# GpSimd issues the gathers of all eight experts ahead of the sends of their results

**Profile.** One profiled execution on the slowest core, in us unless ns is written; L12 is line 12 of the kernel. 1 busy time (PEld: TensorE's weight loads), 2 busy tenths in 40 slices (PEclk: granted clock), 3 DMA queues, 4 the chain that ended last, 5 costly groups with the idle time before them and its releaser, 6 DMA issues.

```text
span 2667.3 us, 83688 instructions
## 1 busy us (share of the span) xinstructions
PE 2260.8 (85%) x36384; PEld 1564.6 (59%) x36480; DVE 1934.9 (73%) x4266; ACT 1274.1 (48%) x2313; POOL 1169.3 (44%) x864
## 2 busy tenths in 40 slices
PE   6959787345899989998999999998999999879775
PEld 3537544233566756666666666666666666645554
DVE  4552354766899878988898889898888889555612
ACT  2323233432565655555655565655656565333221
POOL 1026400002575655655565656565556555300074
PEclk9869888667899999999999999999999999888778
DMA  7101200000111121102111211111101111120012
GB/s 243 57 17 37 54 2 1 0 0 16 30 34 30 34 62 42 30 22 59 42 30 34 63 34 38 34 56 41 38 19 36 28 42 30 50 82 6 13 32 74
DMA packets 62627, 106.28 MB, mean 40 GB/s; under 512 B 12154, under 2 KB 47391, under 8 KB 55734
## 3 DMA queue, kind: packets, MB, share of 16 engines
q1 hardware_dynamic: 57142, 92.66, 12.5%
q0 software_dynamic: 5120, 8.27, 1.5%
HBM read 41.90 MB, written 13.21 MB: 21 GB/s over the span
## 4 chain that ended last, share of the span: by engine, by line
PE 59%; DVE 15%; POOL 10%; issue 10%; ACT 3%; DMA 3%; SPq 1%; POOLq 0%; DVEq 0%; ACTq 0%
PE ps L1932 9%; PE ps L2035 5%; PE ps L2014 5%; PE ps L1953 4%; POOL mem L2650 4%; PE ps L1976 4%; PE ps L1941 3%; PE ps L2094 2%; PE ps L2080 2%; PE ps L1991 2%; PE ps L2071 2%; POOL mem L2663 2%; PE ps L557 2%; DMA mem<-mem 2%; PE ps L1005 2%
## 5 line engine op out<-in xcount | busy, mean ns | idle before, releaser
L2650 POOL TENSOR_TENSOR mem<-mem 128x512 f32<-128x512 f32 x384 | 572.4, 1497 | 603.1 <-DVE mem L2209 586.1
L1932 PE MATMUL ps<-mem 128*128 128x512 f32 x768 | 394.9, 617 | 4.1 <-DVE mem L2209 1.5
L2489 ACT ACTIVATE mem<-ps 128x512 f32<-128x512 f32 x384 | 219.5, 601 | 230.1 <-PE ps L1953 229.5
L2468 ACT ACTIVATE mem<-ps 128x512 f32<-128x512 f32 x384 | 228.7, 600 | 159.9 <-PE ps L1932 119.3
L2204 DVE TENSOR_TENSOR mem<-ps,mem 128x512 f32<-128x512 f32 x384 | 259.3, 675 | 22.6 <-ACT mem L2468 22.4
L2209 DVE TENSOR_TENSOR mem<-ps,mem 128x512 f32<-128x512 f32 x384 | 261.6, 681 | 0.0
L1953 PEld LDWEIGHTS ps<-mem 128*128 128x128 f32 x1536 | 186.1, 144 | 122.8 <-issue 103.8
L2014 PEld LDWEIGHTS ps<-mem 64*64 64x64 f32 x12288 | 193.0, 136 | 79.3 <-issue 75.5
L1941 PE MATMUL ps<-mem 128*128 128x512 f32 x384 | 207.0, 623 | 30.5 <-ACT mem L2528 18.4
L2216 DVE TENSOR_REDUCE mem<-mem 128x16 f32<-128x1024 f32 x192 | 232.4, 1210 | 0.0
L2663 POOL TENSOR_TENSOR mem<-mem 128x1024 f32<-128x1024 f32 x96 | 182.2, 1898 | 103.0 <-DVE mem L2278 103.0
(11 more groups left out here) (286 smaller groups left out, 4215.2 us busy)
## 6 DMA issues: line engine op xcount, KB each, us to landing
mem<-mem SPq DMA_DIRECT2D x48, 768.0 KB, 5.9
mem<-in_Wqkv SPq DMA_DIRECT2D x6, 1536.0 KB, 7.1
mem<-mem SPq DMA_DIRECT2D x36, 256.0 KB, 3.5
y<-mem SPq DMA_DIRECT2D x8, 512.0 KB, 6.2
mem<-in_W12T SPq DMA_DIRECT2D x8, 512.0 KB, 7.7
mem<-y SPq DMA_DIRECT2D x16, 256.0 KB, 4.9
mem<-in_L3W SPq DMA_DIRECT2D x16, 256.0 KB, 5.3
mem<-in_L2Wo SPq DMA_DIRECT2D x6, 512.0 KB, 8.4
```

What stands on the lines that cost most here:

```text
L1932: e.matmul(self.K.ps[:, o, :], self.columns(u, bb), self.K.l2[l % 2]["Wqkv"][:, 512 * i:512 * i + 512], start=True, stop=True, skip_group_ ...
L2468: e.activation(self.SQ[:, 512 * j:512 * j + 512], self.K.ps[:, self.ROTATE[i], :], ACT.Square).then_inc(s("squared"), 1)
L2650: e.tensor_tensor(t1[:, cols], t1[:, cols], self.T2[:, cols], ALU.add).then_inc(s("rotated"), 1)
```

**Old kernel.**

| what | us |
|---|---|
| launches, median of 3 | 2662.05 |
| the profiled launch, its own time | 2669.1 |
| its span in the profile | 2667.3 |
| PE busy in the span | 2260.8 |
| POOL (GpSimd) busy in the span | 1169.3 |
| gather (`mem<-x,mem`, 80 issues), issue to landing, median | 2.6 |
| send (`y<-mem`, 80 issues), issue to landing, median | 2.2 |

**Task.**

```python
B, S, D, E, K = 4, 512, 128, 8, 2
# for both mixtures, in short:
p = softmax(x @ Wrouter.T)             # 2048 x 8
w, who = top_k(p, 2)                   # two experts of each row
slot = place of the row in its expert  # rows past the capacity are dropped
xe = x[rows of expert e]               # up to 640 rows (layer 0), 538 (layer 3)
ye = mlp_e(xe)                         # layer 0: silu gate, layer 3: gelu; hidden 512
x = x + sum over the two of w * ye[slot]
```

**Change tried.** GpSimd issued the gathers of four experts, and then by turns the sends of expert x and the gathers of expert x + 4. It now issues the gathers of all eight experts, and then the sends of the eight in order. The number of DMAs, their sizes, and all waits are as before; only GpSimd's order differs, in both mixtures.

```diff
--- before.py
+++ after.py
@@ -1032,13 +1032,11 @@
         e.tensor_tensor(self.col_ids[:, :, 1], self.col_hot, tiles, ALU.mult).then_inc(s("col_tiles"), 1)
         e.wait_ge(*s.at("rows_stored", 16 * B))
         e.wait_ge(*s.at("indexed", 2))
-        for x in range(4):
+        for x in range(E):
             self.p_fetch(e, x)
         e.wait_ge(K.s["zero"], 128)
         for x in range(E):
             self.p_put(e, x)
-            if x + 4 < E:
-                self.p_fetch(e, x + 4)
 
     def p_fetch(self, e, x):
 
```

**Forecast.** The prediction took GpSimd's instruction stream to bound the last mixture and TensorE the first. Filling GpSimd's waits gave 2662.05 - 11.5 = 2650.5 us, range 2646.5 to 2656.

**After the run.** Run time stayed within half a per cent, down by 0.39%.

The kernel after took 2654.34 us (median of 32 runs, 2646.81 to 2662.36). The kernel before took 2665.8 us in as many runs beside it (2655.89 to 2675.8); its three earlier runs had given 2662.05. The ratio is 0.9961, 95% interval 0.9953 to 0.997: faster, by 8.0 to 12.5 us.

The account below looks back on a forecast made before the run.

Parts of the forecast that it names:

- It fills GpSimd's waits: Last mixture, GpSimd: waits of 4.05, 5.81 and 2.34 us are filled and the last issue ends 11.5 us earlier.
- Nothing is won in the first mixture but perhaps 0.3 us: First mixture: TensorE is the pace, so the tail stays; perhaps 0.3 us won by gathers that TensorE waited for.
- The buffer of expert 3 comes late but has room: Last mixture: later sends of experts 0 to 2 delay this buffer to about 2596.5; its send is due near 2607.
- The later ones have more room: Last mixture: buffers of the experts after expert 3 have more room before their sends; no size given.
- The way to the slower side: Last mixture: forty outstanding gathers make issues 1.6 us, not 1.3 us, costing 24 us, about 2674 us; chance of slower 0.03.
- the start of the sum: Whole kernel: the time before the change, taken as 2662.05 us, from which 11.5 us was subtracted.

**Why the prediction was right, and where a step of it missed.**

**The main cause.** The kernel gained because GpSimd no longer stands idle in the last mixture. Its queue of indirect DMAs is the pace there, and in the old order a send whose result wasn't ready yet stood in front of gathers that TensorE needed: behind the first expert's rows TensorE waited 12.2 us for gathers there, and 0.8 us in the kernel after. From the first gather to the end of the last send the stretch went from 114.82 to 102.74 us. With the new order in the last mixture alone it was 102.94 us and the kernel took 0.9944 of the time before (0.9923 to 0.9965); with the new order in the first mixture alone the stretch stayed 114.90 us and the ratio was 1.0 (0.9983 to 1.0018).

**"It fills GpSimd's waits": right.** The sum was 11.5 us; the stretch lost 12.08 us. The waits of 4.05, 5.81 and 2.34 us went down to the usual 0.30 us, which is 11.3 us; a wait of 0.72 us ahead of the send of expert 3 went with them, and the issues themselves took 0.4 us less. The eight groups of gathers had been reckoned at 52.2 us and took 52.0, the eight groups of sends at 51.4 us and took 50.7. That the waits and not the gathers' number matter was seen when only one expert more was gathered ahead, five in place of four: the stretch was 104.70 us, 10.1 of the 12.1 us.

**"Nothing is won in the first mixture but perhaps 0.3 us": right, as far as the runs can show.** TensorE is the pace there: in the kernel before it was busy 116.21 of 132.80 us and, once the first expert's rows had come, the longest wait in its list was 1.0 us. From the send of expert 2 to that of expert 6 it is 307.14 - 252.71 = 54.43 us in the kernel before, and 54.56, 54.40 and 54.38 us in three more with the old order; it is 299.64 - 245.61 = 54.03 us in the kernel after and 54.02 us with the new order in this mixture alone. So some 0.4 us are won there. At the same granted clock, 0.92, the whole mixture took 133.64 to 134.06 us with the old order and 133.40 and 133.47 us with the new one. The times of whole launches can't resolve so little: with the new order in this mixture alone the interval of the ratio is nearly 5 us each way.

**"The buffer of expert 3 comes late but has room": right. "The later ones have more room": wrong, though it cost nothing.** The prediction had the result of expert 3 late, but still in time for its send, and took the experts behind it to be safer still. The buffers are used again after three experts, so result 3 had to wait for the sends of expert 0. In the kernel after VectorE writes its results like this (its timeline, L1255 is the last piece of each result; the rows are experts 3 to 7):

```profile
2584.85 0.69 DVE L1253 TENSOR_TENSOR mem<-ps,mem 128x512 f32<-128x512 f32 x1 [9.38 <-DMA y<-mem]
2585.46 0.27 DVE L1255 TENSOR_TENSOR mem<-ps,mem 26x128 f32<-26x128 f32 x1
...
2595.36 0.27 DVE L1255 TENSOR_TENSOR mem<-ps,mem 26x128 f32<-26x128 f32 x1
...
2604.55 0.27 DVE L1255 TENSOR_TENSOR mem<-ps,mem 26x128 f32<-26x128 f32 x1
...
2612.94 0.27 DVE L1255 TENSOR_TENSOR mem<-ps,mem 26x128 f32<-26x128 f32 x1
...
2618.86 0.27 DVE L1255 TENSOR_TENSOR mem<-ps,mem 26x128 f32<-26x128 f32 x1
```

VectorE stood idle 9.38 us until a send had landed. Result 3 was done at 2585.73 and its send started at 2596.86, 11.1 us later. For experts 4 and 5 the send started 7.6 and 4.8 us after the result, for expert 6 only 2.7 us (2613.21 and 2615.95), and for expert 7 it is 2622.31 - 2619.13 = 3.2 us. The room shrinks, since the sends of the experts go out 6.4 us apart, while results 3 to 6 came 9.9, 9.2 and 8.4 us apart. The buffer took its part too: result 3 came 12.7 us after result 2, where it came 9.3 us after it in both kernels in which that buffer was free in time (five experts gathered ahead, and the fifth parts left out). The step failed because it compared only GpSimd's own times and left TensorE's pace out, though the 8.39 us between two late experts had been read.

That it cost nothing was luck, for the smallest room had not been worked out. In the kernel before, where a send waited for its result, it started 0.8 us after the result was done (for expert 6 at 2638.02 and 2637.25 us), so of the 2.7 us about 2 were to spare. The profile's own chain of the work that ended last shows how close it was: in the kernel after it leaves GpSimd for the landing of expert 0's sends and then runs over TensorE almost without a break from 2585.69 to 2612.24 us.

```profile
2582.89 1.94 DMA y<-mem
...
2607.67 4.57 PE ps L1005 x40
```

When the fifth gather and send of each expert were left out, which takes some 20 us of issues from GpSimd, this room was used up: the stretch fell by 9.0 us only, to 93.72 us, and waits for results came back ahead of experts 4 to 7.

**The way to the slower side didn't happen.** The fear had been that forty gathers without a pause make each issue take 1.6 us in place of 1.3 us. With forty gathers and then forty sends without a pause each issue of the last mixture took 0.90 to 1.11 us with 0.30 us between them, as before the change. Nor did the gathers pile up: in both kernels a gather landed 2.6 us after its issue (median), so with one every 1.3 us about two are under way at a time.

**The time.** 2650.5 us had been predicted, 2654.34 us were measured. Of the 3.84 us between them 3.75 us are the start of the sum: 2662.05 us was the median of three runs, and over 32 runs the kernel before took 2665.8 us. The gain, 11.5 us predicted, was 2665.8 - 2654.34 = 11.46 us by the medians and 8.0 to 12.5 us by the ratio's interval.

**What to carry to other kernels.**

An engine that issues DMAs in order holds back ready gathers behind a send that still waits. Where every gather has its own buffer, put all of them ahead, or at least as many as keep the engine busy until the first result comes: here one expert more than before gave most of it. Sum the issues of the stretch first (eighty of 1.3 us), compare with its length, and take the idle time between them as the most that a new order can win.

Before counting on more from fewer issues, compare the send's start with the time its result is done, for each expert up to the last. Here 2.7 us was the smallest room, and a send can't start until some 0.8 us after its result, so TensorE was close behind.

**What the runs showed of the hardware.**

An indirect DMA of 26 rows costs GpSimd nearly as much as one of 128. In the last mixture of the kernel after an issue of 26 rows took 0.90 to 0.95 us and one of 128 rows 0.98 to 1.03 us (the very first 1.11 us), both with 0.30 us between. Leaving out the small ones was therefore worth almost a fifth of the issue time for 26 of 538 rows.

The end of an issue isn't the end of its transfer. The chain that ended last in the kernel after shows the data of a send landing 1.93 us after its issue began, where the issue itself took 0.90 us:

```profile
2627.48 1.93 DMA y<-mem
```

The Trainium skill, page "Perfetto Trace Analysis", section "DMA Instruction — SWDGE (GPSIMD)", says that the profiler ends such an instruction when its descriptors are written and not when the data has moved. The trace agrees in this, that the data landed 1.03 us after the issue had ended (1.93 and 0.90 us).

The same code took 2209.66 to 2219.28 us between the mixtures in the six profiled executions, and 178.76 to 187.18 us up to the first gather. A single pair of spans couldn't have measured a gain of 12 us here; the stretch of the mixture itself repeated within 0.2 us (102.74 and 102.94 with the new order, 114.82 and 114.90 with the old one).
